# A projection's second part split by images, with scores issued four units ahead, in a ViT block

## The edit

The projection's second part is divided in two by images: images 0 to 7, then images 8 to 15. The outputs of the parts get banks by a list of twelve. The transposes of tiles 3 and 4 stand between the second and the third output of the first part. The first scores wait for the first part and the first half of the second alone; the second half's queries are projected ahead of `scores(0)`, its keys after `keys(0)`, and their copies stand between the first units' softmax work on VectorE and ScalarE. `RING` is 4: four units of scores are issued ahead of the first transpose of probabilities. Six transposes of the identity into a free bank are issued before that transpose.

```diff
@@ -49,11 +49,11 @@
 NE = 5
 NU_E = 3
 PPAD = 64
-RING = 3
+RING = 4
 W1_STEPS = 6
 UNIT = 2
 NU = B // UNIT
-PART = ((0, 22), (22, N))
+PART = (((0, 22), (0, B)), ((22, N), (0, B // 2)), ((22, N), (B // 2, B)))
 EPS_RMS, EPS_LN = 1e-4, 1e-5
 HALVES = ((512, F), (0, 512))
 
@@ -64,13 +64,13 @@
 
 
 XT_BANK, R1_BANK, EMB_BANK = (0, 1), 2, (3, 4, 5, 6, 7)
-LN1_BANK, QK_BANK = (0, 1, 5, 6, 7), (2, 3, 4, 5, 6, 7)
+LN1_BANK, QK_BANK = (0, 1, 5, 0, 1), (2, 3, 6, 7, 4, 5, 0, 1, 2, 3, 6, 7)
 S_BANK, PV_BANK, KP_BANK, PT_BANK = (0, 1), (2, 3), (4, 5), (6, 7)
 WO_BANK, LN2_BANK, GATE_BANK = (0, 1, 4, 5, 3), (6, 7), 4
 HU_BANK, HV_BANK = (2, 3), (0, 1)
 F1_BANK, YU_BANK, YV_BANK, YP_BANK, F2_BANK = (5, 4), 6, 7, 0, (2, 3)
 
-WARM_BANK, WARM_UP, WARM_START, WARM_GAP, WARM_NORM = 2, 16, 2, 4, 22
+WARM_BANK, WARM_UP, WARM_START, WARM_GAP, WARM_NORM, WARM_PROBS = 2, 16, 2, 4, 22, 6
 
 
 def vit_tower(nc: bass.Bass, x, g1, wp, bp, g2, w_qkv, w_out, moe_w1, moe_b1, moe_w2, moe_b2,
@@ -356,11 +356,11 @@
         def _(pe):
             pe.wait_ge(consts, 1)
 
-            def keep_warm(n):
+            def keep_warm(n, spare=WARM_BANK):
 
 
                 for _ in range(n):
-                    nc.tensor.transpose(bank[WARM_BANK][:, 0:128], ident[:], ident[:])
+                    nc.tensor.transpose(bank[spare][:, 0:128], ident[:], ident[:])
 
             keep_warm(WARM_UP)
 
@@ -437,18 +437,15 @@
                                                xn[0:ROWS[t], t, k * EH:(k + 1) * EH], ident[0:ROWS[t], 0:ROWS[t]])
                 last.then_inc(ln1_ps, 1)
 
-            def project(part):
-
-                n0, n1 = PART[part]
-                for s in range(4):
-                    o = 4 * part + s
-                    if o >= len(QK_BANK):
-                        pe.wait_ge(q_ready, o - len(QK_BANK) + 1)
+            def project(part, outs):
+
+                (n0, n1), (b0, b1) = PART[part]
+                for s in outs:
                     for k in range(2):
                         last = nc.tensor.matmul(
-                            bank[QK_BANK[o % len(QK_BANK)]][0:QR, 0:B * (n1 - n0)],
+                            bank[QK_BANK[4 * part + s]][0:QR, 0:(b1 - b0) * (n1 - n0)],
                             wqk[:, k, 2 * s:2 * s + 2, :].rearrange("r g f -> r (g f)")[:, 0:QR],
-                            xnT[:, k, :, n0:n1], start=(k == 0), stop=(k == 1))
+                            xnT[:, k, b0:b1, n0:n1], start=(k == 0), stop=(k == 1))
                     last.then_inc(qk_ps, 1)
 
             for t in range(3):
@@ -456,16 +453,18 @@
             pe.wait_ge(xnT_ready, 3)
             pe.wait_ge(wqk_in, 32)
             pe.wait_ge(consts, 6)
-            project(0)
+            project(0, (0, 1))
             for t in range(3, NT):
                 transpose_ln1(t)
+            project(0, (2, 3))
             pe.wait_ge(xnT_ready, NT)
-            project(1)
+            project(1, range(4))
 
             def scores(u):
-                pe.wait_ge(q_ready, 4)
-                pe.wait_ge(k_ready, 6)
-                pe.wait_ge(kd_ready, 2)
+                ch = u * UNIT // (B // 2)
+                pe.wait_ge(q_ready, 2 * (ch + 2))
+                pe.wait_ge(k_ready, 3 * (ch + 2))
+                pe.wait_ge(kd_ready, ch + 2)
                 if u >= 2:
                     pe.wait_ge(sub_ready, u - 1)
                 for i in range(UNIT):
@@ -489,6 +488,10 @@
                 last.then_inc(kp_ps, 1)
 
             def probs(u):
+                if u == 0:
+                    pe.wait_ge(k_ready, 9)
+                    pe.wait_ge(kd_ready, 3)
+                    keep_warm(WARM_PROBS, PT_BANK[0])
                 pe.wait_ge(p_ready, u + 1)
                 if u >= 2:
                     pe.wait_ge(pT_ready, u - 1)
@@ -502,6 +505,8 @@
 
                 pe.wait_ge(pT_ready, u + 1)
                 pe.wait_ge(kp_ready, 2 * (u + 1))
+                if u == 0:
+                    pe.wait_ge(q_ready, 6)
                 if u >= 2:
                     pe.wait_ge(ov_ready, u - 1)
                     pe.wait_ge(oa_ready, 2 * (u - 1))
@@ -512,10 +517,15 @@
                 last.then_inc(pv_ps, 1)
 
 
+            pe.wait_ge(q_ready, 2)
+            pe.wait_ge(q_ready, 2)
+            project(2, (0, 1))
             scores(0)
             scores(1)
             keys(0)
-            scores(2)
+            project(2, (2, 3))
+            for u in range(2, RING):
+                scores(u)
             probs(0)
             for u in range(NU):
 
@@ -741,8 +751,11 @@
             exponentials(0)
             copy_keys(0)
             exponentials(1)
+            take_k(2)
             exponentials(2)
             copy_probs(0)
+            for u in range(3, RING):
+                exponentials(u)
             for u in range(NU):
                 if u + 1 < NU:
                     copy_probs(u + 1)
@@ -947,13 +960,14 @@
             def take_q(o, p, part):
 
                 dve.wait_ge(qk_ps, o + 1)
-                n0, n1 = PART[part]
+                (n0, n1), (b0, b1) = PART[part]
+                shape = [QR, b1 - b0, SLOTS, n1 - n0]
                 nc.vector.tensor_tensor(
-                    q_bd[:, p, :, :, n0:n1],
-                    bank[QK_BANK[o % len(QK_BANK)]][0:QR, 0:B * (n1 - n0)].rearrange("r (b o n) -> r b o n", b=B, o=1)
-                    .broadcast_to([QR, B, SLOTS, n1 - n0]),
-                    slot_mask[:].rearrange("r (o s q) -> r o s q", o=1, q=1)
-                    .broadcast_to([QR, B, SLOTS, n1 - n0]), ALU.mult).then_inc(q_ready, 1)
+                    q_bd[:, p, b0:b1, :, n0:n1],
+                    bank[QK_BANK[o]][0:QR, 0:(b1 - b0) * (n1 - n0)].rearrange("r (b o n) -> r b o n", b=b1 - b0, o=1)
+                    .broadcast_to(shape),
+                    slot_mask[:].rearrange("r (o s q) -> r o s q", o=1, q=1).broadcast_to(shape),
+                    ALU.mult).then_inc(q_ready, 1)
 
             def row_max(u):
                 dve.wait_ge(s_ps, u + 1)
@@ -1011,10 +1025,14 @@
             take_q(5, 1, 1)
             take_k(1)
             shift(0)
+            take_q(8, 0, 2)
             shift(1)
+            take_q(9, 1, 2)
             sums(0)
+            take_k(2)
             sums(1)
-            shift(2)
+            for u in range(2, RING):
+                shift(u)
             for u in range(NU):
                 if u + 2 < NU:
                     sums(u + 2)
@@ -1142,11 +1160,10 @@
 
 def key_block(k_bd, bank, part, p, hg):
 
-    n0, n1 = PART[part]
+    (n0, n1), (b0, b1) = PART[part]
     rows = slice(hg * HPAD, hg * HPAD + HALF)
-    return (k_bd[rows, p, :, hg, n0:n1],
-            bank[QK_BANK[(4 * part + 2 + p) % len(QK_BANK)]][rows, 0:B * (n1 - n0)]
-            .rearrange("r (b n) -> r b n", b=B))
+    return (k_bd[rows, p, b0:b1, hg, n0:n1],
+            bank[QK_BANK[4 * part + 2 + p]][rows, 0:(b1 - b0) * (n1 - n0)].rearrange("r (b n) -> r b n", b=b1 - b0))
 
 
 def value_block(oT, bank, u, s):
```

## The computation

```python
# x (16, 3, 96, 96) -> 36 patches of 768 per image
h = rms_norm(rms_norm(patches, g1) @ Wp + bp, g2)            # (16, 36, 192)
# attention on the normalised tokens; the keys also serve as values
qkv = layernorm(h) @ w_qkv
q, k, _ = split(qkv, 3)                                      # 12 heads of 16
s = einsum('binh,bjnh->bijn', q, k) * 192 ** -0.5
p = softmax(s, axis=2)
h = h + einsum('bijn,bjnh->binh', p, k).reshape(16, 36, 192) @ w_out
# 6 class tokens of each image: gated experts; 30 patch tokens: one MLP
h = h + ffn(layernorm(h))
```

## Where the time went without the edit

| what | before |
|---|---|
| time, median of 3 runs | 108.91 us (106.34 to 108.91) |
| the profiled execution: its time | 106.41 us |
| the profiled execution: its span | 104.6 us |
| its granted TensorE clock, mean | 0.93 of full speed |
| busy PE (TensorE matmul) | 89.3 us, 85% of the span |
| busy PEld (TensorE weight load, overlaps PE) | 76.4 us |
| busy DVE (VectorE) | 57.8 us |
| busy ACT (ScalarE) | 44.8 us |
| busy POOL (GpSimd) | 27.9 us |
| the chain that ended last, by engine | PE 67%, DVE 17%, POOL 5%, issue 5%, ACT 3% |

### Profiler output for the unedited kernel

The page is one execution under the profiler, slowest core; times in us unless marked ns, Lnnn a source line. Parts: engine busy times, 40 slices in busy tenths (PEclk is TensorE's granted clock), DMA queues, the critical chain, the costliest instruction groups (busy, mean ns, idle before and its releaser), DMA issues.

```text
span 104.6 us, 1786 instructions
## 1 busy us (share of the span) xinstructions
PE 89.3 (85%) x618; PEld 76.4 (73%) x618; DVE 57.8 (55%) x169; ACT 44.8 (43%) x123; POOL 27.9 (27%) x53
## 2 busy tenths in 40 slices
PE   4939999899469787779999998598999999999960
PEld 4829997899336486669999997494346887779950
DVE  4987278939668443963446892369896330122120
ACT  5774592005350295443546999602276424100000
POOL 7800000055539600084325552022740000000000
PEclk9995899999999999975558999999999999999998
DMA  2999930536999999999100000000000000000120
GB/s 22 280 295 236 238 58 0 156 102 104 274 236 244 235 220 253 336 327 318 44 0 0 0 3 6 0 0 0 0 0 9 0 0 0 0 6 28 48 65 28
DMA packets 11541, 10.91 MB, mean 104 GB/s; under 512 B 3590, under 2 KB 9542, under 8 KB 11532
## 3 DMA queue, kind: packets, MB, share of 16 engines
q1 hardware_dynamic: 11260, 10.79, 41.4%
q10 hardware_dynamic: 272, 0.00, 0.1%
HBM read 10.35 MB, written 0.44 MB: 103 GB/s over the span
## 4 chain that ended last, share of the span: by engine, by line
PE 67%; DVE 17%; POOL 5%; issue 5%; ACT 3%; DVEq 0%; POOLq 0%; ACTq 0%
PE bank L448 8%; PE bank L592 8%; PE bank L657 7%; PE bank L509 7%; PE bank L474 6%; PE bank L382 5%; PE bank L496 4%; PE bank L536 3%; DVE to_hb L787 3%; PE bank L375 3%; PE bank L486 3%; PE bank L570 3%; ACT x_buf L696 2%; PE bank L638 2%; PE bank L644 2%
## 5 line engine op out<-in xcount | busy, mean ns | idle before, releaser
L382 PE MATMUL bank<-wp_g,xT_buf 128*128 128x192 f32 (+1 forms) x60 | 11.8, 347 | 0.0
L382 PEld LDWEIGHTS bank<-wp_g,xT_buf 128*128 128x128 f32 (+1 forms) x60 | 10.4, 196 | 0.0
L342 POOL TENSOR_TENSOR p_sb<-s_sub,e_inv 108x288 f32<-108x288 f32 x8 | 5.3, 668 | 17.8 <-DVE e_inv L986 17.8
L448 PE MATMUL bank<-x_buf,oT 96*112 96x352 f32 (+1 forms) x32 | 8.3, 411 | 1.8 <-ACT x_buf L696 1.8
L474 PE MATMUL bank<-k_bd,xr_buf 112*108 112x72 f32 x64 | 8.9, 297 | 0.6 <-DVE k_bd L1005 0.6
L474 PEld LDWEIGHTS bank<-k_bd,xr_buf 112*108 112x108 f32 x64 | 8.6, 217 | 1.1 <-issue 1.1
L509 PE MATMUL bank<-pT,kp 100*96 100x108 f32 x64 | 8.8, 289 | 0.2 <-issue 0.2
L363 PE MATMUL bank<-ident 128*128 128x128 f32 x46 | 7.6, 326 | 1.5 <-POOL ones L286 1.5
L448 PEld LDWEIGHTS bank<-x_buf,oT 96*112 96x112 f32 x32 | 5.5, 176 | 4.1 <-ACT x_buf L696 2.3
L509 PEld LDWEIGHTS bank<-pT,kp 100*96 100x96 f32 x64 | 8.0, 193 | 0.4 <-issue 0.4
L680 ACT ACTIVATE squares<-x_buf 96x256 f32<-96x256 f32 x15 | 6.2, 417 | 4.3 <-DMA x_buf<-in_x_dram 3.8
(11 more groups left out here) (126 smaller groups left out, 180.8 us busy)
## 6 DMA issues: line engine op xcount, KB each, us to landing
a<-in_L_ffn_A_W_dram SPq DMA_DIRECT2D x10, 576.0 KB, 10.6
x_buf<-in_x_dram SPq DMA_DIRECT2D x6, 288.0 KB, 6.6
wp_g<-in_L_tok_Wp_dram SPq DMA_DIRECT2D x2, 288.0 KB, 5.7
x_buf<-in_L_ffn_moe_W_dram SPq DMA_DIRECT2D x1, 576.0 KB
w<-in_L_ffn_moe_W_dram SPq DMA_DIRECT2D x1, 576.0 KB, 8.0
oT<-in_L_attn_w_qkv_dram SPq DMA_DIRECT2D x2, 144.0 KB, 7.0
out_dram<-xn SPq DMA_DIRECT2D x3, 96.0 KB
wo<-in_L_attn_w_out_dram SPq DMA_DIRECT2D x6, 24.0 KB
```

What stands on the lines that cost most here:

```text
L382: return nc.tensor.matmul(bank[EMB_BANK[t]][0:ROWS[t], 0:E], xT[:, kt, TN[t] * B:TN[t + 1] * B], wp_g[:, (kt % 2) * C + kt // 2, :], start ...
L448: last = nc.tensor.matmul(bank[QK_BANK[o % len(QK_BANK)]][0:QR, 0:B * (n1 - n0)], wqk[:, k, 2 * s:2 * s + 2, :].rearrange("r g f -> r (g f ...
```

## On the chip

New time over old: 0.953, so faster.

The changed kernel takes 101.21 us (median of four executions, 101.08 to 101.69); beside it the kernel before took 107.62 us (106.27 to 108.91). The ratio is 0.953, interval 0.948 to 0.958. The profiled execution took 101.69 us with a span of 99.9 us, against 106.41 and 104.6 before, so the pair of traces has 4.7 us to explain. The ratios of the experiments further down are taken against executions of the kernel before beside them, without those in which its clock was low for longest, and so they lie nearer to 1 than this 0.953.

The account below looks back on a forecast made before the run. TensorE, at a pace set by its clock, was taken to bound attention. The terms -1.2 - 5.0 + 0.8 = -5.4 us led from 106.4 to 101.0 us; the median, put a little higher, was 102.0 us, range 99.8 to 107.0.

Parts of the forecast that it names:

- the main reason: In attention's first three rounds: TensorE's clock holds at full instead of falling to 0.50, worth 5.0 us.
- Two terms of its sum: First probabilities ready 1.2 us earlier (-1.2); little slack on VectorE and ScalarE in the full-clock rounds (+0.8).
- three slow rounds: Attention rounds 0 to 2 took 11.74 us, about 5.0 us more than three rounds of 2.23 us at full clock.
- The charge of 0.8 us for VectorE and ScalarE: In attention's rounds at full clock: these engines have little slack at that pace, so 0.8 us is added.
- The gain ahead of the loop: Before the first probabilities: divided projection brings scores 1.9 us earlier, copies return some, probabilities ready 1.2 us earlier.
- the 0.7 us that the second half's copies were to give back: On VectorE before the first probabilities: the copies reduce the scores' 1.9 us gain to 1.2 us.
- the thin stretch: Before the first transpose of probabilities, 40.2 to 45.6 us: TensorE busy for 3.60 of 5.40 us; filled, the clock should hold.
- The prediction's slower case: In attention: clock falls anyway, one or two rounds earlier and longer, 1.7 us per further round; slower by over 2% 0.06.
- its slower cases of 114 and 107 us: In attention: four further rounds at half clock against 1.2 us saved, about 114 us; dip unchanged, only 1.2 us won, near 107.

## Review

### Why the prediction was right, and where its steps missed

The prediction was 102.0 us, from 99.8 to 107.0; measured were 101.21 us, against 107.62 before. The range and the direction held, and so did the main reason. Two terms of its sum were off, and a shift that it did not have in the sum came in besides, so that the nearness of the two times is in part luck.

**The main cause of the measured gain is TensorE's clock in the attention loop**, the stretch from the first transpose of probabilities to the output projection. In the profiled execution before, the clock stood at 0.50 (1.2 GHz) for the whole of 45.6 to 55.2 us, behind a wait of 1.22 us for the first probabilities; in the changed kernel it stood at 1.00 (2.4 GHz), and the loop went from 22.65 to 17.58 us. Filling that one gap of the old kernel with eight idle transposes, with nothing else changed, made the loop 17.81 us: 4.84 us are the clock, with the order as it was. The prediction said about 5.0 us for three slow rounds (a round is the loop's turn for one unit of two images). The Trainium skill, page "TensorE: Matmul & The Clock Gate", section "HAM oscillation — how this bites in real kernels", tells of a kernel in which TensorE waits between bursts of matmuls, falls back to the lower clock, and is sped up by a loop order without those waits. This case agrees in part: the loop took 17.81 us with the wait filled against 22.65, but the clock also held behind a wait of 1.57 us in the changed order.

That size belongs to a long fall. In the trace of the old kernel with idle transposes in earlier gaps only, the fall in the loop lasted 3.4 us and the loop took 19.46 us, 1.65 more than with the last gap filled.

**The charge of 0.8 us for VectorE and ScalarE was wrong.** The prediction took 0.8 us off because these engines would not keep up with a loop at full clock. They did: with the gap filled in the old order a round took 50.51 - 48.28 = 2.23 us, just as the rounds at full clock in the kernel before, and TensorE was busy for 9.55 of 9.60 us. In the changed kernel the chain that ended last does run through VectorE and GpSimd from 41.1 to 57.4 us, but its rounds at 50.85, 53.08 and 55.30 us come at the same pace.

**The gain ahead of the loop was mis-sized: 1.2 us was said, 1.65 us is what the order gives.** From the first transpose of the layer norm to the first transpose of probabilities the kernel before took 16.31 us; the changed kernel without its idle transposes took 14.66 us, in an execution at full clock there. The first scores came 2.35 us earlier in that stretch (after 9.70 us instead of 12.05), where 1.9 was said; the 0.7 us that the second half's copies were to give back came as said. In the profiled execution of the changed kernel itself this came to nothing (16.52 us), as the clock fell to 0.50 during the first part of the projection, where eight instructions took 4.07 instead of 2.62 us and four transposes 0.63 instead of 0.39. The prediction had looked for a fall in attention alone. So the profiled pair differs by 4.7 us: 5.07 from the loop, less 0.2 ahead of it and 0.2 by which the stage began later.

**The start of the stage moved, which the prediction left out.** The other three executions of the changed kernel have spans of 99.3 to 99.4 us. They have no trace, but the changed kernel without its idle transposes has the same span (99.4 us) and mean clock (0.997), and there the sum closes: 4.90 us from the loop (17.75) and 1.65 ahead of it, less 1.36 by which the layer norm's transposes began later (30.10 instead of 28.74 us), are 5.2 us, the difference to the span of 104.6 before. Some 0.9 of the 1.36 us come from TensorE's slower work in the embedding, where the first ten matmuls took 3.41 us instead of 2.75 in the kernel before and 1.79 at full clock, and 0.43 from one VectorE operation ahead of it (3.84 us instead of 3.42); the change doesn't touch that stage. The 6.4 us between the medians are larger because the four executions before lay at 106.3 and at 108.9 us, and the trace is of another, at 106.4.

**What holds the clock was only half right.** The prediction named three fillers of the thin stretch together: the moved projection, a fourth unit of scores, six idle transposes. Without the six the kernel took 101.21 us; with scores three ahead 100.84 us; without both 101.28 us, although TensorE then waited 1.57 us for the first probabilities. The divided projection and the moved transposes held the clock in the loop by themselves, and so did eight idle transposes in the old order. With that wait made 2.54 us long the clock fell again in the profiled execution, for 3.5 us, and the loop took 19.18 us; the three others, untraced, took 100.72 to 100.77 us. Nine idle transposes in two earlier gaps of the old kernel, with the last gap left open, brought no gain that shows (105.40 us, the old kernel 104.83 beside it). Why the old order with a wait of 1.22 us falls more often, by the mean clocks, than the new one with 1.57 us stays open. Denser work ahead of the wait is not enough of a reason: with the two earlier gaps of the old kernel filled TensorE was busy for 4.36 of 4.50 us ahead of a wait of 1.23 us, and the clock fell all the same.

**The ways to the other side.** The prediction's slower case, the clock falling earlier and for longer, did not come: the fall in the profiled execution of the changed kernel was earlier, from 31.9 us, but it lasted 3.4 us and cost 1.7 us. The prediction's sum starts from 106.4 us, but its slower cases of 114 and 107 us do not; from 106.4 the same terms give about 112 and 105.2 us. In the kernel before a long low clock is common: among 14 executions measured beside the experiments, six had a mean clock of 0.936 or lower (the profiled one above has 0.930) and took 106.3 to 108.92 us, eight had 0.964 to 0.981 and took 103.38 to 104.83. The changed kernel and the three variants of it without a lengthened wait had 0.966 or more and took 100.27 to 101.73 us in 15 executions; a sixteenth took 172.56 us, for a reason that stays unknown. So the gain depends on the execution that one compares with: it is about 3% against the quicker ones before (ratios of 0.969 to 0.973 for these variants), and more against the others. Part of what the change brings is that the time depends less on where the clock happens to fall.

### What to carry to other kernels

Look at the granted clock by stretches before anything else: a stretch at 0.50 behind a short wait of TensorE can cost more than the wait itself (4.84 us behind 1.22 us here), and a few idle transposes in exactly that wait are a cheap test of it, which also gives the size. Compare lengths of stages and several executions, not two spans: one profiled execution can lose a real gain (1.65 us here) to a fall of the clock elsewhere. When a reorder and a filler come together, run each alone; here, in the traced executions, either was enough for the clock, and only the reorder gave the rest. And hold the recorded clock against the time of like matmuls: ten of them took 3.41 us in one trace and 1.79 in another, both at a recorded 1.00.

### What the runs showed of the hardware that had not been expected

The fall of the clock is not a fixed property of a kernel: one and the same program had it in some executions and not in others (mean clocks of the kernel before from 0.92 to 0.981). In attention it came 0.5 to 1.6 us after TensorE had started again: behind waits of 1.22 us (for more than 9.6 us), 1.23 us (for 3.7 us at a mean of 0.54) and 2.54 us (for 3.5 us at 0.51), and not behind waits of 0.81, 1.06 and 1.57 us in the changed order. The waits of about 1.5 and 0.9 us ahead of the projection stand in all eight traces, with a fall behind them in two. So the length of a wait alone does not decide it; what else does is not shown.

At the edges a stretch shows values between, 0.51 or 0.54, where it holds part of either level. The Trainium skill, page "TensorE: Matmul & The Clock Gate", section "What's actually happening", tells of two states of the clock and none between; stretches that lie wholly inside a fall or outside one show 0.50 and 1.00 here. In two of the eight traces, those with a mean clock of 0.997, the record shows 1.00 also where matmuls of the embedding took 3.41 us instead of 1.79, as at half clock. A mean clock near 1 is thus no proof that none of the work ran slowly.
